# Expert outputs stored in slot order and gathered by GpSimd, with the expert stage unrolled

### What is the reference?

```python
x = x + time_mix(layernorm(x), ...)
x = x + ffn(layernorm(x), ...)
x = x + retention(layernorm(x), ...)
x = x + ffn(layernorm(x), ...)

def ffn(x):      # E = 64 experts, F = 64, K = 4 chosen of each token, 2 shared
    logits = flat @ router_w
    scores = softmax(logits)
    _, topk_idx = top_k(logits + router_bias, K)
    w = take(scores, topk_idx);  w = w / w.sum()
    comb = zeros(n, E).at[arange(n), topk_idx].set(w)
    g = silu(einsum('nd,edf->nef', flat, wg));  u = einsum('nd,edf->nef', flat, wu)
    routed = einsum('ne,nef,efd->nd', comb, g * u, wd)
    shared = einsum('nsh,shd->nd', silu(flat @ swg) * (flat @ swu), swd)
    return routed + shared
```

### Which lines change?

Rows of `slots_x` carry no pair number any more, and each row is scattered four times from one normalised copy (`xn`) that is kept for all 32 tiles. `slots_y` is in slot order and is written by plain DMA from SyncE; the slot numbers stay in SBUF (`k.slot`), and GpSimd gathers the rows by indirect DMA, four of 128 rows for each tile, in retention and in the final sum. The slots are zeroed once instead of twice. The expert stage is unrolled: GpSimd copies the gate and up weights (three buffers), ScalarE copies the two down weights of a pair into the two halves of the partitions, and TensorE's down products read one half each. In routing the first steps are in another order, and the slot number is rearranged so that two tiles interleave. Retention's GpSimd loop is unrolled.

```diff
 class Choices:
-    def load(self, sp, t):
+    def gather(self, pool, t):
         if t >= self.G:
-            sp.wait_ge(self.sem("added"), 2 * self.K * ((t - self.G) // 2 + 1))
-        sp.dma_start(self.ring[:, t % self.G], self.y[t]).then_inc(self.sem(f"in{t % self.G}"), 16)
+            pool.wait_ge(self.sem("added"), 2 * self.K * ((t - self.G) // 2 + 1))
+        for i in range(self.K):
+            pool.indirect_dma_start(out=self.ring[:, t % self.G, i, :], in_=self.k.slots.y, out_offset=None,
+                                    in_offset=bass.IndirectOffsetOnAxis(ap=self.k.slot[:, t, i:i + 1], axis=0))\
+                .then_inc(self.sem(f"in{t % self.G}"), 16)
...
 # routing, VectorE, slots_of
-                steps.link(dve.tensor_copy(slot[:, BLK * n:BLK * (n + 1), :].rearrange("p t i -> p (t i)"), slot_f))
+                steps.link(dve.tensor_copy(row, slot_f))
+                steps.step(dve.tensor_scalar(within, row, P - 1, None, ALU.bitwise_and))
+                steps.link(dve.tensor_scalar(odd, row, P.bit_length() - 1, 1, ALU.logical_shift_right, ALU.bitwise_and))
+                steps.link(dve.scalar_tensor_tensor(within, odd, float(1 - P), within, ALU.mult, ALU.add))
+                steps.link(dve.tensor_tensor(slot[:, BLK * n:BLK * (n + 1), :].rearrange("p t i -> p (t i)"), row, within,
+                                             ALU.add))
...
 # routing, GpSimd
-                scatter(n, 0)
...
-                renumber(n, 3)
-                scatter(n, 3)
+                for j in range(BLK):
+                    t = BLK * n + j
+                    for i in range(K):
+                        pool.indirect_dma_start(out=slots.x, in_=xn[:, t, :], in_offset=None,
+                                                out_offset=bass.IndirectOffsetOnAxis(ap=slot[:, t, i:i + 1], axis=0))\
+                            .then_inc(sem(f"landed{n}"), 16)
...
 # expert stage (all engines unrolled over NP = 96 pairs)
+        def load_experts(engine, held, first):      # 16 registers at a time, every RING = 8 pairs
...
         def _(sp):
+            def store(n):
+                sp.wait_ge(sem("y_kept"), n + 1)
+                sp.dma_start(y_v[n], ytile[:, n % YRING]).then_inc(sem(f"y_out{n % YRING}"), 16)
...
         def _(pool):
-                for j in range(2):
-                    pool.indirect_dma_start(
-                        out=slots.y, in_=ytile[:, n % YRING, j, :], in_offset=None, bounds_check=slots.pairs - 1,
...
+                if n >= 3:
+                    pool.wait_ge(sem("h_full"), n - 2)
+                for j in range(2):
+                    pool.tensor_copy(weights[:, n % 3, j],
+                                     wgu[:, :, bass.ds(held[n][j], 1), :].rearrange("p h o n -> p h (o n)"))\
+                        .then_inc(sem("weights_ready"), 1)
...
         def _(pe):
+            def down(n):
...
+                for j in range(2):
+                    rows = slice(j * F, (j + 1) * F)
+                    last = pe.matmul(y_ps[n % 2][:, j, 0:D], ht[rows, n % 2, j * P:(j + 1) * P],
+                                     wd_pair[rows, n % 2, :], start=True, stop=True)
...
+            for s in range(NP + 3):
+                if s < NP:
+                    transposes(s)
+                if 1 <= s < NP + 1:
+                    hidden(s - 1)
+                if s >= 3:
+                    down(s - 3)
...
         def _(act):
+            def stage_down(n):
...
+                if n >= 2:
+                    act.wait_ge(sem("y_full"), n - 1)
+                for j in range(2):
+                    copied = act.activation(wd_pair[j * F:(j + 1) * F, n % 2, :],
+                                            wd[0:F, bass.ds(held[n][j], 1), :].rearrange("p o n -> p (o n)"), ACT.Copy)
+                copied.then_inc(sem("wd_ready"), 1)
+            for s in range(NP + 2):
+                if s < NP:
+                    keep_xt(s)
+                if 1 <= s < NP + 1:
+                    silu(s - 1)
+                if s >= 2:
+                    if (s - 2) % RING == 0:
+                        load_experts(mybir.EngineType.Activation, held, s - 2)
+                    stage_down(s - 2)
...
         def _(dve):
-                        dve.tensor_copy(weights[:, place % 2, j],
...
-                    dve.tensor_copy(goes_to[:, place, :], xin[:, place, :, D].bitcast(I32)).then_inc(sem("numbers_kept"), 1)
...
+                for j in range(2):
+                    cols = slice(j * P, (j + 1) * P)
+                    product = dve.tensor_tensor(ht[j * F:(j + 1) * F, n % 2, cols], sig[F:2 * F, n % 2, cols],
+                                                h_ps[n % 2][F:2 * F, cols], ALU.mult)
...
 # final sum
+        @block.gpsimd
+        def _(pool):
+            for t in range(NT):
+                choices.gather(pool, t)
...
-            for t in range(NT):
-                choices.load(sp, t)
...
 # retention, GpSimd (G = 4, H = 2, TB = 8, B = 4)
+            for t in range(G):
+                choices.gather(pool, t)
             thirds = values.rearrange("p t g (s d) -> p (t g) s d", d=DH)
...
-            for h in range(H):
-                layernorm_power(h)
+            choices.gather(pool, G)
+            choices.gather(pool, G + 1)
+            layernorm_power(0)
+            choices.gather(pool, G + 2)
+            choices.gather(pool, G + 3)
+            layernorm_power(1)
...
-            with pool.Fori(0, B - 1) as b:
+            for b in range(B - 1):
+                for t in range(6):
+                    choices.gather(pool, TB * (b + 1) + t)
                 layernorm_power(H * (b + 1))
+                for t in range(6, TB):
+                    choices.gather(pool, TB * (b + 1) + t)
                 layernorm_power(H * (b + 1) + 1)
```

More of the change, by code:

```diff
@@ L453, in settled, with experts @@
         dve.wait_ge(self.sem("added"), 2 * self.K * pairs)
-def experts(nc, k, phase, zeroed, wd_loads, router_w, router_bias, w_gu, w_d, sw_gu, sw_d, out=None):
+def experts(nc, k, phase, turn, router_w, router_bias, w_gu, w_d, sw_gu, sw_d, out=None):
     NT, D = k.res.shape[1], k.res.shape[2]
@@ L471, in experts @@
     arena.at = 0
[L472 to L477, removed]
+    TRING, LRING, HRING = 3, 3, SH + 2
+    xn = arena.take(NT, D)
+    XN_END = arena.at
     sgu = arena.take(KH, 2 * SH * P)
@@ L491, in experts @@
     wgu = arena.take(KH, E, 2 * F)
-    slot = arena.take(NT, K).bitcast(I32)
-    pair = arena.take(NT, K).bitcast(I32)
-    gate = k.gate
+    slot, gate = k.slot, k.gate
     expert_row = arena.take(NX).bitcast(I32)
@@ L506, in experts @@
     slot_f = arena.take(BLK * K)
+    row = arena.take(BLK * K).bitcast(I32)
+    within = arena.take(BLK * K).bitcast(I32)
+    odd = arena.take(BLK * K).bitcast(I32)
     gate_max = arena.take(NT)
@@ L523, in experts @@
     sg = arena.take(2, N)
-    HRING = SH + 2
     sht = arena.take(HRING, N)
     arena.at = at_experts
-    XRING, YRING = 8, 4
-    xin = arena.take(XRING, 2, W)
-    goes_to = arena.take(XRING, 2).bitcast(I32)
+    XRING, YRING, RING = 6, 4, 8
+    xin = arena.take(XRING, 2, D)
     xt = arena.take(2, 2 * KH * P)
-    weights = arena.take(2, 2, KH, 2 * F)
+    weights = arena.take(3, 2, KH, 2 * F)
     sig = arena.take(2, 2 * P)
     ht = arena.take(2, 2 * P)
+    wd_pair = arena.take(2, D)
     ytile = arena.take(YRING, 2, D)
@@ L540, in experts @@
     AHEAD = 2
-    LANDED = 16 * BLK * K // 2
+    LANDED = 16 * BLK * K
+    WD_LOADS = NB + 3
     with ExitStack() as ctx:
@@ L573, in load_down @@
                 sp.dma_start(wd[0:F, first:end], w_d[first:end].rearrange("e f d -> f e d")).then_inc(k.wd_in, 16)
[L575 to L601, removed]
+            assert XN_END == NB * BLK * D and SGU_END % D == 0
+            scratch_end = -(-SCRATCH_END // D)
+            load_down(scratch_end, E)
+            for n in range(NB):
+                if n == NB - 3:
+                    sp.wait_ge(sem("tile_expert"), 1)
+                    sp.dma_start(slots.expert.rearrange("(p j) -> p j", j=2), tile_expert_i[0:NX // 2])\
+                        .then_inc(sem("expert_out"), 16)
+                    sp.wait_ge(sem("expert_out"), 16)
+                    sp.dma_start(expert_row[0:1], slots.expert.rearrange("(o n) -> o n", o=1)).then_inc(sem("expert_in"), 16)
+                    sp.wait_ge(sem("picks_done"), NB)
+                    load_down(SGU_END // D, scratch_end)
+                sp.wait_ge(sem(f"landed{n}"), LANDED)
+                load_down(BLK * n, BLK * (n + 1))
@@ L613, in transposes @@
                 for j in range(BLK):
-                    last = pe.transpose(tp[:, j * P:(j + 1) * P], tiles_of(xa, n, ARING)[:, j, h * P:(h + 1) * P],
+                    last = pe.transpose(tp[:, j * P:(j + 1) * P], xn[:, BLK * n + j, h * P:(h + 1) * P],
                                         k.ident[:, :])
@@ L672, in _ @@
             logits(0)
+            transposes(1, 0)
+            transposes(1, 1)
```

(220 more changed lines are left out.)

97 lines of the change are left out of this document (18 added, 79 removed).

### What did one profiled run look like?

The page is one execution under the profiler, slowest core; times in us unless marked ns, Lnnn a source line. Parts: engine busy times, 40 slices in busy tenths (PEclk is TensorE's granted clock), DMA queues, the critical chain, the costliest instruction groups (busy, mean ns, idle before and its releaser), DMA issues. The chain is left out here.

```text
span 1797.4 us, 26797 instructions
## 1 busy us (share of the span) xinstructions
PE 1428.4 (79%) x7368; PEld 975.9 (54%) x7369; DVE 1124.3 (63%) x2797; ACT 530.3 (30%) x1007; POOL 859.1 (48%) x860
## 2 busy tenths in 40 slices
PE   6665568998799999829898989957998889999920
PEld 3333345555577777615555565634565567777720
DVE  6766558765266666643757576749767256655648
ACT  4766532221133333213120404022222133333300
POOL 3666627766167666711020203017767356666730
PEclk9887778999999999959898979968999998989965
DMA  9800052224466564152433330034222465555339
GB/s 360 326 1 0 0 241 90 87 94 113 131 179 179 175 174 140 44 191 106 145 140 142 142 142 0 2 130 174 90 94 87 128 202 156 169 169 152 98 137 330
DMA packets 133028, 245.38 MB, mean 137 GB/s; under 512 B 24594, under 2 KB 94278, under 8 KB 132436
## 3 DMA queue, kind: packets, MB, share of 16 engines
q1 hardware_dynamic: 101684, 176.74, 31.1%
q0 software_dynamic: 30720, 67.74, 10.3%
q10 hardware_dynamic: 544, 0.00, 0.0%
HBM read 121.38 MB, written 139.74 MB: 145 GB/s over the span
## 5 line engine op out<-in xcount | busy, mean ns | idle before, releaser
L1057 POOL DMA_INDIRECT pairs_y<-arena x384 | 378.2, 985 | 245.2 <-DVE arena L1159 166.9
L816 POOL DMA_INDIRECT slots_x<-arena x256 | 269.9, 1054 | 107.9 <-issue 66.4
L1103 PE MATMUL moe_ey<-arena 64*128 x768 | 224.5, 414 | 1.3 <-DVE arena L1172 1.3
L1090 PE MATMUL moe_eh<-arena 128*128 128x128 f32 x1536 | 216.7, 287 | 0.0
L1090 PEld LDWEIGHTS moe_eh<-arena 128*128 128x128 f32 x1536 | 199.5, 203 | 1.2 <-issue 1.2
L1123 ACT ACTIVATE arena<-moe_ext 128x512 f32<-128x512 f32 x192 | 114.6, 597 | 288.3 <-PE moe_ext L1079 282.0
L1164 DVE TENSOR_TENSOR arena<-arena,moe_eh 64x256 f32<-64x256 f32 x192 | 81.2, 423 | 178.2 <-PE moe_ey L1103 169.0
L1079 PE MATMUL moe_ext<-ident,arena 128*128 128x128 f32 x768 | 131.8, 297 | 45.7 <-issue 32.0
L1103 PEld LDWEIGHTS moe_ey<-arena 64*128 64x128 f32 x768 | 133.7, 193 | 38.8 <-issue 5.4
L1079 PEld LDWEIGHTS moe_ext<-ident,arena 128*128 128x128 f32 x768 | 85.2, 147 | 110.8 <-issue 96.3
L659 PE MATMUL moe_down<-arena 128*128 128x256 f32 x512 | 125.3, 399 | 24.0 <-DVE arena L937 13.2
(11 more groups left out here) (222 smaller groups left out, 2199.5 us busy)
## 6 DMA issues: line engine op xcount, KB each, us to landing
slots_x<-empty_slots SPq DMA_DIRECT2D x96, 520.0 KB, 8.3
arena<-slots_x SPq DMA_DIRECT2D x192, 260.0 KB, 2.8
arena<-pairs_y SPq DMA_DIRECT2D x64, 512.0 KB, 4.9
arena<-w_gu SPq DMA_DIRECT2D x2, 8192.0 KB
pairs_y<-arena POOLq DMA_INDIRECT x384
residual<-x SPq DMA_DIRECT2D x8, 512.0 KB, 4.7
slots_x<-arena POOLq DMA_INDIRECT x256, 2.6
out<-residual SPq DMA_DIRECT2D x4, 1024.0 KB, 8.9
```

Of the source, the lines that this page charges most:

```text
L816: pool.indirect_dma_start(out=slots.x, in_=tiles_of(ring, n, depth)[:, j, :], in_offset=None, out_offset=bass.IndirectOffsetOnAxis(ap=slot ...
L1057: pool.indirect_dma_start(out=slots.y, in_=ytile[:, n % YRING, j, :], in_offset=None, bounds_check=slots.pairs - 1, oob_is_err=False, out_ ...
L1090: last = pe.matmul(h_ps[place % 2][:, j * P:(j + 1) * P], weights[:, place % 2, j, h, :], xt[:, place % 2, (j * KH + h) * P:(j * KH + h + ...
L1103: last = pe.matmul(y_ps[place % 2][:, j * D:(j + 1) * D], ht[0:F, place % 2, j * P:(j + 1) * P], wd[0:F].rearrange("f e d -> f (e d)")[:, ...
```

### What were the times without the change?

| | before |
|---|---|
| time of the profiled execution / its span | 1799.18 / 1797.4 us |
| busy: TensorE, its weight loads | 1428.4 (79%), 975.9 us |
| busy: VectorE, ScalarE, GpSimd | 1124.3 (63%), 530.3 (30%), 859.1 us (48%) |
| instructions profiled | 26797 |
| mean granted TensorE clock | 0.878 of full speed |
| DMA | 245.38 MB, 137 GB/s mean |
| time mix and start of routing | 0 to 265 us |
| routing and shared experts, first and second | 265 to 487, 1215 to 1437 us |
| expert stage, first and second | 487 to 785, 1437 to 1730 us (with the ends) |
| retention | 785 to 1215 us |
| final sum | 1730 to 1797 us |

### What happened to the run time?

New time over old: 1.0116, so slower.

The kernel after takes 1819.05 us, the median of 10 runs (1811.59 to 1823.45), against 1795.88 us for the kernel before in the same sessions: a ratio of 1.0116, 95% interval 1.0093 to 1.0140. It is slower by 1.2%, some 23 us between the two medians, and the interval lies wholly above 1.

A forecast was written before the change was run, and what follows sets the result against it. TensorE was taken to bound the expert steps before, ScalarE after. Terms of -109, -10, +116, +14 and -4 us gave +7, raised to +19 for stalls and ScalarE's copy chain: 1815 us, range 1765 to 1865.

The forecast's parts named there:

- The final sum: Last stage: 128 gathers, each 0.98 us plus a 0.30 us gap, make it about 177 us against 61, +116, all exposed.
- Retention: Retention stage: its 128 gathers mostly hide under the chunks, except before the masks and first normalisation at its start, +14 us.
- The expert steps: Expert stages: a pair step falls from 2.82 to 2.25 us, so 192 steps save about 109 us.
- Its load becomes 1.72 us: Expert step: ScalarE's work with two added down-weight copies is 1.72 us; with register loads 2.1 to 2.3, the new step.
- may overlap: Expert step: a pair's down products use two row halves and may run together; no separate size in the likeliest case.
- The drains: Expert stages: the two drains of indirect stores of y go, saving about 10 us.
- The allowance of 12 us: Whole kernel: possible stalls of unrolled instructions and ScalarE's copies in a two-deep chain raise the sum from +7 to +19.
- Routing: Routing stages: ScalarE loses number work and VectorE gains four small operations, taken as -4 us.

### Why was the prediction right, and where it was not?

The forecast was slower, 1815 us; 1819.05 us were measured. The main cause of the outcome is the final sum: fetching its rows by 128 gathers of the pool, at 1.25 us each, made that stage 172.0 us where 32 plain loads took 61.4. With plain loads put back in that stage alone, which leaves out which rows belong to which token, the kernel took 1712.5 us instead of 1819.05. All else that the change did, retention's loss included, comes to a kernel faster by about 4%.

- **The final sum, forecast at +116 us: right.** It was +110.6. The price came from the scatters of the kernel before, 0.98 us and a gap of 0.30; the gathers took 0.95 and 0.30. It is per instruction: gathers of half the rows took 0.90 us, of half the bytes 0.95. The Trainium skill says in "Perfetto Trace Analysis", under DMA Instruction — SWDGE (GPSIMD), that the profiled window of such an instruction ends when the descriptors are written and not when the data has moved; the trace agrees, with 0.95 us on the pool and a median of 2.7 us from issue to landing.
- **Retention, forecast at +14 us and all at its start: right.** It was +16.9. With plain loads there alone the first normalisation came 15.9 us sooner and the stage was 17.5 us shorter. Sixteen gathers delayed the masks, eight the first normalisation; the forecast had named both.
- **The expert steps, forecast at -109 us by a step of 2.25 us: the sum came near, the reason was wrong.** The steps gave about -81 us; with the ends of the stages (below) it was -102.5 where -119 had been forecast. The step that failed is "Its load becomes 1.72 us, with the register loads for experts about 2.1 to 2.3, which I take as the new step": ScalarE was taken as the engine that sets the step. Its work is 0.597 + 0.375 + 2 x 0.416 = 1.80 us, and it does not set the step. TensorE sets it, at 2.11 us where nothing is late. No row shows the 0.4 to 0.6 us for register loads; with the loads of x on time the mean step was 2.15 us, 0.04 above TensorE's 2.11, so whatever they took, they did not set it. With both down products on one half of the rows that step became 2.54 us and the kernel 1849.6 us, with ScalarE's work unchanged. The forecast had the row halves only as something that "may overlap", and gave them no term; they are worth 0.43 us a step, from 2.54 in the kernel before. Another 0.28 us or so went with the loop, whose turns cost TensorE 0.18 us a step, and with a granted clock that rose from 0.96 to 1.00 in the stretches read.
- **What was not seen: late loads.** The average step was 2.41 us, not 2.11. The change put the stores of y on SyncE's queue, which carried only the loads of x in this stage before, and each load stood behind a store that waits for y. In the kernel before TensorE waited for `slots_x` only at the start of each expert stage. With the stores put three pairs later on the queue, the step became 2.15 us and the kernel 1772.05 us. So the change left 47 us in the queue's order, and the forecast of 2.25 lay between 2.11 and 2.41, two numbers that it did not know. That it came near is luck in this term.
- **The drains (the ends of the expert stages), forecast at -10 us: too small.** From VectorE's last copy of y to the next stage it was 15.2 and 15.3 us before, and 3.7 and 5.1 us after: -21.7 us. That is the part of the expert stages' -102.5 us that the steps did not give.
- **The allowance of 12 us for stalls of the unrolled code** has no row of its own to stand on. It stood in for the steps' shortfall, which was the queue. Routing, forecast at -4 us, gave -1.1.
- **Time mix, -3.9 us, was not forecast.** No run isolates it, and other edits of the same kernel put that stage at 231.5 to 233.0 us, so it may be scatter.

### What carries over to other kernels?

Before rows that are written once and read once are moved from scattered stores to gathered loads, ask under what each would run: the scatters of this kernel hid under TensorE's steps, the gathers of the last stage hid under nothing. But look at the step that is left, too: two scatters of 0.98 us with a gap of 0.30 are 2.56 us a pair, which fitted under a step of 2.82 and would not under 2.15; by these numbers they would have kept some 79 us of 192 steps (an estimate; no run has the scatters with the faster step). Price an indirect DMA per instruction, from one in the same trace, and count them. When stores join a queue that feeds an engine with loads, look at what each load now stands behind: here six buffers did not help, for a load could not be issued before the store ahead of it, and that store waited for its y. The shorter the step, the more it shows: the waits for x in both expert stages, products and weight loads added, were 60.2 us with both down products on one half of the rows, a step of 2.54 us on time, and 166.2 us with 2.11.

### What did the runs show of the hardware that was not expected?

- Two down products with 64 rows each, on different halves of TensorE's rows, take 0.30 us for their four weight loads where the same on one half take 0.73, with an unchanged 0.33 us before the next transposes. The Trainium skill says in "TensorE: Matmul & The Clock Gate", Part 3, that matmuls in different row groups run at the same time in one array; the trace agrees, with a step shorter by 0.43 us.
- The gap of 0.33 us after the down products was there with addresses from registers and is still there without them; no run here shows what it is.
- A gather costs the pool almost the same for 64 rows as for 128 (0.90 against 0.95 us). The Trainium skill says in "DMA: Bandwidth & Descriptors", under Anatomy of one DMA — SWDGE (gpsimd) path, that many descriptors can be emitted before their cost shows; the trace agrees for 64 to 128 rows, 0.05 us.
